# Two graph layers on one core: the epilogue's pieces placed later in the programs of ScalarE and VectorE

### Which function is being tuned?

```python
A_hat = adj + eye;  deg = sum(A_hat, axis=1);  d = where(deg > 0, rsqrt(deg), 0)
x = layernorm(x + (d[:, None] * A_hat * d[None, :]) @ x @ W.T + b)
scale = reciprocal(sum(adj, axis=1) + beta)
x = layernorm(x + scale[:, None] * (adj @ x + beta[:, None] * x) @ kernel + bias)
```

### Which lines change?

The constants that place the pieces are changed. In half-blocks from the block behind the one that completes the row, the copy goes from 2 to 5 in both layers. In the first layer the residual goes from 4 to 8, the statistics from 5 to 8, the moments from 6 to 9, the shift from 8 to 11, the normalisation from 10 to 12 and the split of the features from 12 to 14. In the second layer the residual goes from 4 to 8 (a quarter behind each of four halves), the statistics from 8 and 9 to 12 and 14, the moments from 10 to 15, the shift from 12 to 18, the normalisation from 13 and 14 to 20 and 21, the store from 15 to 22, and the bias of the next row from 14 to 15. The diagonal's pieces stand one block earlier. A row of the second layer has 16 half-blocks, so pieces of one row now stand behind blocks up to two rows on, and those of row 14 reach past the end of the flow, which both programs walk four positions further before the epilogue of row 15.

```diff
-DIAGONAL_AHEAD, BETA_AHEAD = 2, 6
-COPY_OUT = 2
-RESIDUAL, STATS, MOMENTS, SHIFT = 4, 5, 6, 8
-NORMALISE, SPLIT_X1 = 10, 12
-STATS1, MOMENTS1, SHIFT1, NORMALISE1, STORE1, BIAS1 = 8, 10, 12, 13, 15, 14
+DIAGONAL_AHEAD, BETA_AHEAD = 3, 7
+COPY_OUT = 5
+RESIDUAL, STATS, MOMENTS, SHIFT = 8, 8, 9, 11
+NORMALISE, SPLIT_X1 = 12, 14
+STATS1, MOMENTS1, SHIFT1, NORMALISE1, STORE1, BIAS1 = 12, 15, 18, 20, 22, 15
...
@@ scalar @@
             assert not chunks
+            for n in range(len(flow), len(flow) + 4):
+                behind(n, 0)
+                behind(n, 1)
             copy_out(2 * NP - 1)
             normalise(2 * NP - 1, z[:, 1, :])
             store(LAST)
...
@@ vector, in behind @@
-                        if STATS1 <= o < STATS1 + 2:
-                            row_stats(e, range(2 * (o - STATS1), 2 * (o - STATS1) + 2))
+                        if o in (STATS1, STATS1 + 2):
+                            row_stats(e, range(o - STATS1, o - STATS1 + 2))
...
```

### What did one profiled run look like?

How to read it: one execution, slowest core, us unless ns; L and a number is a source line. 1 busy time by engine, 2 the same in 40 slices (tenths; PEclk the granted TensorE clock), 3 DMA queues, 4 the chain that set the end, 5 groups by cost and what they waited for, 6 DMA issues and landing times.

```text
span 502.4 us, 4726 instructions
## 1 busy us (share of the span) xinstructions
PE 420.1 (84%) x1592; PEld 293.7 (58%) x1592; DVE 421.0 (84%) x569; ACT 255.2 (51%) x329; POOL 48.8 (10%) x57
## 2 busy tenths in 40 slices
PE   0053758999967978899899996999999999999992
PEld 0031424444445546567776774687878788888871
DVE  3969797979499589959956988998989898998982
ACT  1000000002536128637627886987968779696951
POOL 0000000000200020001001122102020110102020
PEclk9998796999988989899999998999999999999998
DMA  8999999299994899999748874899999999996000
GB/s 346 408 421 421 418 367 424 110 421 411 400 357 187 335 420 384 417 412 360 307 155 279 316 280 166 298 349 389 355 388 352 387 351 391 361 393 253 20 20 23
DMA packets 24504, 161.41 MB, mean 321 GB/s; under 512 B 2848, under 2 KB 3104, under 8 KB 5408
## 3 DMA queue, kind: packets, MB, share of 16 engines
q1 hardware_dynamic: 23328, 159.02, 80.7%
q10 hardware_dynamic: 1152, 2.10, 1.1%
HBM read 159.01 MB, written 2.10 MB: 321 GB/s over the span
## 4 chain that ended last, share of the span: by engine, by line
PE 44%; DVE 35%; issue 6%; POOL 5%; ACT 4%; DMA 4%; SPq 1%; POOLq 0%; DVEq 0%; ACTq 0%
PE bank L690 15%; DVE low_blocks L479 14%; DVE work L466 11%; PE bank L705 9%; PE bank L706 9%; PE bank L707 9%; DMA early_blocks<-adj_in 4%; POOL power L324 2%; DVE work L542 2%; ACT hi_a L350 2%; PE bank L725 2%; DVE stats L553 2%; PE bank L737 1%; POOL rstd L333 1%; ACT feat L374 1%
## 5 line engine op out<-in xcount | busy, mean ns | idle before, releaser
L479 DVE TENSOR_TENSOR low_blocks<-blocks,hi_a 128x1024 fp32r<-128x1024 f32 x176 | 208.8, 1215 | 16.2 <-ACT hi_a L350 16.0
L350 ACT ACTIVATE hi_a<-blocks 128x1024 fp32r<-128x1024 f32 x176 | 176.4, 1050 | 37.0 <-PE bank L707 35.6
L705 PE MATMUL bank<-hi_a,hi_x 128*128 128x512 f32 x256 | 103.7, 405 | 7.3 <-DVE low_blocks L479 6.8
L706 PE MATMUL bank<-low_blocks,hi_x 128*128 128x512 f32 x256 | 100.4, 392 | 0.0
L707 PE MATMUL bank<-hi_a,lo_x 128*128 128x512 f32 x256 | 100.3, 392 | 0.0
L690 PE MATMUL bank<-blocks,scaled 128*128 128x512 f32 x208 | 96.4, 616 | 0.0
L705 PE MATMUL bank<-hi_a,hi_y 128*128 128x512 f32 x128 | 55.5, 434 | 16.4 <-DVE low_blocks L479 11.0
L690 PEld LDWEIGHTS bank<-blocks,scaled 128*128 128x128 f32 x208 | 40.8, 199 | 47.5 <-issue 47.0
L466 DVE TENSOR_TENSOR work<-work,blocks 128x2048 f32<-128x2048 f32 x29 | 66.4, 2289 | 1.6 <-DMA blocks<-adj_in 0.2
L705 PEld LDWEIGHTS bank<-hi_a,hi_x 128*128 128x128 f32 x256 | 48.4, 189 | 26.0 <-DVE low_blocks L479 15.6
L355 ACT ACTIVATE late_y_blocks<-late_y_blocks 128x2048 f32<-128x2048 f32 x1 | 1.9, 1910 | 118.0 <-DMA late_y_blocks<-rows_in 118.0
(11 more groups left out here) (65 smaller groups left out, 365.8 us busy)
## 6 DMA issues: line engine op xcount, KB each, us to landing
blocks<-adj_in SPq DMA_DIRECT2D x120, 1024.0 KB, 5.5
early_blocks<-adj_in SPq DMA_DIRECT2D x12, 1024.0 KB, 13.1
staging_blocks<-adj_in SPq DMA_DIRECT2D x5, 1024.0 KB, 10.9
blocks<-rows_in SPq DMA_DIRECT2D x5, 1024.0 KB, 9.1
late_y_blocks<-adj_in SPq DMA_DIRECT2D x4, 1024.0 KB, 5.8
feat<-x_in SPq DMA_DIRECT2D x8, 256.0 KB, 13.1
out<-work ACTq DMA_DIRECT2D x8, 256.0 KB, 3.7
late_y_blocks<-rows_in SPq DMA_DIRECT2D x1, 1024.0 KB, 16.5
```

Of the source, the lines that this page charges most:

```text
L350: nc.scalar.activation(hi_a[:, half % NHI, :], slot_of(u.load.slot)[:, h * HALF:(h + 1) * HALF], ACT.Copy).then_inc(hi_ready, 1)
L479: nc.vector.tensor_tensor(low_of(u.load.slot)[:, here], slot_of(u.load.slot)[:, here], hi_a[:, half % NHI, :].bitcast(f32), ALU.subtract). ...
L705: nc.tensor.matmul(dst[:, :], hf, ha, start=start and kk == 0, stop=False)
L706: nc.tensor.matmul(dst[:, :], hf, la, start=False, stop=False)
```

### How fast was the old version?

| | |
|---|---|
| median of 3 runs | 505.2 us (504.38 to 505.55) |
| the profiled execution | 504.16 us, span 502.4 us, mean granted TensorE clock 0.955 |
| TensorE matmuls busy | 420.1 us (84%) |
| VectorE busy | 421.0 us (84%) |
| ScalarE busy | 255.2 us (51%) |
| GpSimd busy | 48.8 us (10%) |
| mean DMA rate | 321 GB/s over the span |

### What did the forecast say?

The prediction took TensorE to bound the second layer. From the median of 505.2 us then known, its terms -4 - 1 + 2.5 + 0.5 = -2 us gave 503.2 us, range 498.5 to 507.5 us.

### Faster or slower?

Change in run time: +0.7%.

| | before | after |
|---|---|---|
| median | 504.45 us (504.0 to 505.55, 6 runs) | 508.19 us (506.69 to 509.41, 6 runs) |
| ratio | | 1.007, 95% interval 1.0046 to 1.0093 |
| profiled execution, span | 504.16 us, 502.4 us | 507.49 us, 504.9 us |
| TensorE, VectorE, ScalarE busy | 420.1, 421.0, 255.2 us | 416.4, 421.9, 260.4 us |

The change makes the kernel slower by 0.7%. The profiled execution is one of the quicker ones after the change: its span is 2.5 us longer than that of before, where the medians differ by 3.7 us.

The account below looks back on a forecast made before the run.

Parts of the forecast that it names:

- The handover: Where the first layer hands over to the second: normalisation waits of 1.30 us nearly go, clock falls less, 4 us gained.
- The last row: In the last row, ScalarE's 5.10 us wait for a shift: the shift gets more time, giving back 1 us.
- The second layer's rows: At the second layer's projections, TensorE waits for ScalarE's later copy until VectorE has built up a lead: 2.5 us lost.
- The last copy: At the end, the last copy stands behind the row before's normalisation, moments and store: 0.5 us lost, if VectorE is ahead.
- The way to be slower: VectorE never builds its lead; seven projections wait 1 us or more, last copy three; little handover gain: about 508.5 us; slower 0.27.

### Why was the prediction wrong?

The prediction was 503.2 us with a range up to 507.5 us, and a gain as the likeliest outcome. The kernel took 508.19 us against 504.45 us, a loss of 0.7%. The forecast was a sum from 505.2 us, the median then known: 4 us gained where the first layer hands over to the second, 1 us gained in the last row, 2.5 us lost in the second layer's rows, 0.5 us lost at the last copy. The measured change is +3.7 us instead of -2.

In what follows, a row is a row of blocks: 0 to 7 are those of the first layer in the order of their completion, 8 to 15 those of the second. When it is complete, ScalarE copies its accumulator out and TensorE projects the copy. The handover is the stretch from the projection of row 3 to that of row 8. A high half is the rounded half of a block that ScalarE makes, from which VectorE makes the low half; TensorE needs both.

**The cause.** The change puts pieces of other rows ahead of ScalarE's copy of the accumulator, and TensorE, whose program has the projection at a fixed place, stands still until the copy has ended. It does so in two places. In the second layer the projections of rows 9 to 12 wait 0.47 to 1.48 us in the trace, 3.3 us together; with that layer's copy put back to where it was, and the last copy of all ahead of the row before's normalisation, these waits are gone and the kernel took 502.45 us beside 507.11 us for the changed kernel. At the handover the scaling of a diagonal, moved one block earlier by the change, is one more piece of 1.26 us ahead of the copy of row 4, which comes 1.95 us late; with the scaling put back as well the kernel took 500.16 us. That is 0.9% faster than the kernel before (504.59 us in those runs), so what is left of the change is a gain of 4.4 us (1.1 us in the handover, 1.4 us in rows 8 to 14 and 1.7 us in the last row by the traces), and the two places turned it into a loss. The gain of 4 us that the forecast set against them was not there: at the handover TensorE's waits for VectorE fell by only 1.0 us. Of the first difference, 4.66 us, the traces show 2.7 us in the rows themselves; 1.1 us more are a lowered clock in the handover, which one trace had and the other hadn't, and that clock is not shown to come from the copy.

Point by point:

- **The handover, forecast as a gain of 4 us.** That step failed. The trace lost 2.3 us there. The forecast let TensorE gain what VectorE loses in two waits of 1.30 us for ScalarE's normalisation, and more through the clock. Those two waits did go, but others came in their place: between 281 and 333 us VectorE waits 7.4 us for high halves, where it waited 0.6 us before the change, most of it behind other pieces of ScalarE. TensorE's waits for VectorE fell from 6.1 to 5.1 us only. Even with the second layer's copy and the diagonal put back, which took 500.16 us, the handover is only 1.1 us shorter than before the change, and not 4.
  On top of that came a loss that the forecast didn't price. It counted the later copy only for the second layer, and left out the diagonal, which had moved too. At row 4 TensorE waits 1.95 us for the copy, and from there to the projection of row 5 it takes 5.34 us instead of 3.62, 1.7 us more, at the lowered clock. Pieces of these lengths stood in the trace of the kernel before, though in another order. In the trace after they add up, from the high half at 283.50 us, to 1.06 + 1.63 + 0.63 + 1.26 + 1.04 + 0.57 = 6.2 us (they overlap a little in the rows) up to the end of the copy, while TensorE has three half-blocks left before the projection, 3 x 6 matmuls that start 0.23 us apart, 4.1 us. The difference is the wait of 1.95 us. With the scaling of the diagonal alone put back the kernel took 505.21 us, and the handover 49.25 instead of 52.37 us: the wait at row 4 is 0.79 us, a wait for a low half further on is shorter by about 1.2 us, and the clock doesn't fall in that trace.
- **The last row, forecast as a gain of 1 us:** right in kind, and 1.7 us by the trace. VectorE and ScalarE are done with the low and high halves early, and the matmuls of that row run without a gap up to the last projection.
- **The second layer's rows, forecast as a loss of 2.5 us:** 2.1 us by the trace, and half of the mechanism. The forecast let TensorE wait until VectorE had built up a lead. That is what rows 9 and 10 show, where ScalarE waits 0.55 and 0.42 us for VectorE's shift and TensorE then 0.76 and 0.63 us for the copy; in rows 13 and 14 the shift is in time and TensorE doesn't wait. But the larger part, 1.48 and 0.47 us at rows 11 and 12, comes from the scaling of a diagonal, which the forecast left out. With the scaling one block later the largest wait moved on by a row, from 1.48 us at row 11 to 1.47 us at row 12. That the sum came out near the forecast is in part luck.
- **The last copy, forecast at 0.5 us:** nothing in the changed kernel. The cost showed where the lead was gone: with the second layer's copy put back and the last copy left behind the row before's normalisation and store, TensorE waited 3.1 to 3.3 us for it, against 0.69 us in the changed kernel. The likely reading is that the waits of the rows had bought VectorE the lead that hid it: all kernels whose rows wait for copies end without this wait.
- **The way to be slower, named as 508.5 us,** met the time, but only in part by its mechanism. It had VectorE never build up its lead, a wait at each of the seven projections and 3 us at the last copy, with little won at the handover. Four of the seven waited, two of them for a late shift; the last copy cost nothing; and the handover lost 2.3 us. So the time was met by luck.

The obvious remedy was wrong too. With the copy put back in both layers, and all else as changed, the kernel took 509.0 us. With the copy put back only for the first layer it took 512.59 us: there the late copy is part of the gain, since ScalarE no longer stands at it while TensorE completes a row, and VectorE gets 19.03 instead of 14.71 us of work done in the 26 us before the handover, when TensorE is full anyway. And with the copy alone moved in the kernel before, the time was 508.7 us, with 2.1 us more in the handover. So the copy and the other pieces have to move together in the first layer, and not in the second.

That ScalarE's queue is strictly first in, first out, and that matmuls start and complete in program order, is what the Trainium skill says in "PSUM — Partial Sum Buffer", section "Engine vs sequencer instructions". The trace agrees: the accumulator of row 4 was complete well before 287 us, and its copy still began at 288.78 us, behind all pieces that stand ahead of it.

### What carries over to other kernels?

Before a piece that another engine waits for is moved back in an engine's program, write down for every place what will then stand ahead of it, also where two layers or stages share the constant, and set that sum against the time that the waiting engine needs to get there. Do it for the engine at its fullest lead, from the moment at which a buffer comes back to it: what doesn't fit from there (row 4, 6.2 against 4.1 us) no lead hides, and what just fits (row 13, 4.0 against 4.1 us) leaves nothing for one more piece. Ask also what the engine whose wait goes will wait for next: here VectorE's waits moved from normalisations to high halves, and TensorE gained 1.0 us. And undo one part in one stage at a time, since the same constant can gain in one stage what it loses in the other.

### What did the runs show of the hardware?

The granted clock of TensorE doesn't follow from the length of a wait alone. Behind 1.95 us of idleness at row 4 it fell to 0.50, the 1.2 GHz level, in one trace of the changed kernel, and stayed at 1.00 in the other:

```profile
289.41 1.16 PE L743 MATMUL bank<-w_sb,work 128*128 128x128 f32 x8 [1.95 <-ACT work L367]
...
294.75 1.05 PE L743 MATMUL bank<-w_sb,work 128*128 128x128 f32 x8
```

```profile
289.57 1.16 PE L743 MATMUL bank<-w_sb,work 128*128 128x128 f32 x8 [1.95 <-ACT work L367]
293.32 1.05 PE L743 MATMUL bank<-w_sb,work 128*128 128x128 f32 x8
```

From the projection of row 4 to that of row 5 it took 5.34 us in the first and 3.75 us in the second. So the same program lost about 1.6 us there in one execution and not in the other. Two more traces, those of the kernels with the second layer's copy put back and the diagonal as changed, have a wait of 1.95 and 1.97 us at row 4, and in both the granted clock is 1.00 from 291 to 301 us. The changed kernel's six runs spread over 2.7 us, those of the kernel before over 1.6 us; that this clock makes the greater spread is not shown, since not every execution has a trace.
